# Counting stage of a graph network: pairs of 64-row matmuls of 125 columns become one matmul of 128 rows and 250 columns over a half-zero operand

## What was changed

Each pair of matmuls (node n of the lower half, node n of the upper half, 64 rows by 125 columns each) becomes one matmul of 128 rows and 250 columns. `hot_code` gets twice the columns: the lower 64 partitions carry their codes in columns 0 to 124 and zeros in 125 to 249, the upper 64 partitions the reverse. GpSimd writes the zeros once at the start of the stage; VectorE writes each half's codes with an instruction of its own over 64 partitions, and the two instructions stand apart in its program. The counts of a unit lie in PSUM as four areas of 256 columns, node by node, and the eviction reads them in that order.

```diff
-        hot_code = sb("hot_code_b", [P, 2, OH // RUN, C, RUN], HF)
+        hot_code = sb("hot_code_b", [P, 2, OH // RUN, 2 * C, RUN], HF)
...
+            @block.gpsimd
+            def _(pool):
+                for k in range(2):
+                    for half in range(2):
+                        pool.memset(hot_code[half * KB:half * KB + KB, k, :, (1 - half) * C:(1 - half) * C + C, :], 0.0) \
+                            .then_inc(blanked, 1)
...
-                def make_hot(t, k, to, codes, n):
+                def make_hot(t, k, to, codes, n, rows=slice(0, P)):
                     wait(dve, used, units_before(t) + (k - 1) * FOURS)
-                    shape = [P, OH // RUN, n, RUN]
-                    dve.tensor_tensor(to[:, k], count_to[:, 0:n, :].unsqueeze(1).broadcast_to(shape),
-                                      codes[:, bass.ds(t, 1), k * OH:k * OH + OH].rearrange("p o (g i) -> p (o g) i", i=RUN)
+                    shape = [rows.stop - rows.start, OH // RUN, n, RUN]
+                    dve.tensor_tensor(to[rows, k], count_to[rows, 0:n, :].unsqueeze(1).broadcast_to(shape),
+                                      codes[rows, bass.ds(t, 1), k * OH:k * OH + OH].rearrange("p o (g i) -> p (o g) i", i=RUN)
                                       .unsqueeze(2).broadcast_to(shape), ALU.is_equal).then_inc(hot, 1)
+
+                def make_hot_code(t, k, half):
+
+                    make_hot(t, k, hot_code[:, :, :, half * C:half * C + C, :], code_t, C, slice(half * KB, half * KB + KB))
...
-                        make_hot(t, 1, hot_code, code_t, C)
+                        make_hot_code(t, 1, 0)
+                        make_hot_code(t, 1, 1)
...
                     if behind:
                         add(t - 1, 1)
+                    if ahead:
+                        make_hot_code(t + 1, 0, 0)
+                    if behind:
                         sum_relation(t - 1, 1 - e, 3)
                         add(t - 1, 2)
-                    if has(t, -1):
-                        make_hot(t + 1, 0, hot_code, code_t, C)
+                    if ahead:
+                        make_hot_code(t + 1, 0, 1)
...
-                    act.activation(batch[:, e, 0:n, :, at:at + 4],
-                                   banks[:, area:area + n * 512].rearrange("p (h n c) -> p h c n", h=n, c=P)[:, :, 0:C, :],
+                    counts = banks[:, area:area + 1024].rearrange("p (n c) -> p n c", c=256)[:, :, 0:n * C]
+                    act.activation(batch[:, e, 0:n, :, at:at + 4], counts.rearrange("p n (h c) -> p h c n", h=n),
                                    ACT.Copy).then_inc(evicted, 1)
...
                     if v == 0:
-                        pe.wait_ge(hot, t * 4 + (k * 2 + 2))
+                        if isinstance(t, int) and t == 0:
+                            pe.wait_ge(blanked, k * 2 + 2)
+                        pe.wait_ge(hot, t * 6 + (k * 3 + 3))
                     wait(pe, evicted, units_before(t) + (x - 1))
                     for n in range(4):
-                        for half in range(halves(t)):
-                            rows, at = slice(half * KB, half * KB + KB), x % 2 * 1024 + half * 512 + n * P
-                            g, i = (v * 4 + n) // RUN, (v * 4 + n) % RUN
-                            last = pe.matmul(banks[:, at:at + C], hot_low[rows, k, g, :, i], hot_code[rows, k, g, :, i],
-                                             start=True, stop=True)
+                        at = x % 2 * 1024 + n * 256
+                        g, i = (v * 4 + n) // RUN, (v * 4 + n) % RUN
+                        last = pe.matmul(banks[:, at:at + 2 * C], hot_low[:, k, g, :, i], hot_code[:, k, g, :, i],
+                                         start=True, stop=True)
                     last.then_inc(used, 1)
```

More of the change, by code:

```diff
@@ L630, in adjacency_and_first_layer @@
         of_rel = batch[:, 1].rearrange("p h c n -> p (h c n)")[:, 0:R * T * KB].rearrange("p (r t k) -> p r t k", r=R, t=T)
-        hot, used, evicted, vec, counted = (sem(n) for n in ("hot", "used", "evicted", "vec", "counted"))
+        blanked, hot, used, evicted, vec, counted = (sem(n) for n in ("blanked", "hot", "used", "evicted", "vec", "counted"))
         store = [sem(f"store{e}") for e in range(2)]
@@ L756, in one_pass @@
                 def one_pass(t, e):
-                    here = has(t, 0)
+                    here, behind, ahead = has(t, 0), has(t, 1), has(t, -1)
                     if here:
@@ L763, in one_pass @@
                     if here:
-                        make_hot(t, 1, hot_code, code_t, C)
+                        make_hot_code(t, 1, 0)
+                        make_hot_code(t, 1, 1)
                     if isinstance(t, int) and t == 0:
                         count()
-                    behind = has(t, 1)
                     if behind:
@@ L786, in _ @@
                 make_hot(0, 0, hot_low, low_t, P)
-                make_hot(0, 0, hot_code, code_t, C)
+                make_hot_code(0, 0, 0)
+                make_hot_code(0, 0, 1)
                 passes(dve, one_pass)
```

## The computation

```python
h = jnp.maximum(_layernorm(x, axis=-1), 0.0)
x = x + _L0_gnn_ref(h, edge_index, edge_type_5, L0_gnn_weights, L0_gnn_roots, L0_gnn_biases)
...
def _rgcn_conv(h, src, dst, edge_types, W, root, bias):
    seg = dst * R + edge_types                       # R = 5
    msg = h[src]
    sums = jax.ops.segment_sum(msg, seg, num_segments=N_NODES * R)
    sums = sums.reshape(N_NODES, R, -1)
    cnt = jax.ops.segment_sum(jnp.ones((src.shape[0],), h.dtype), seg, num_segments=N_NODES * R).reshape(N_NODES, R, 1)
    mean = sums / jnp.maximum(cnt, 1.0)
    return jnp.einsum('nrd,rde->ne', mean, W) + h @ root + bias
```

## Baseline

| what | value |
|---|---|
| time, median of 3 (lowest, highest) | 3386.01 us (3385.23, 3391.57) |
| profiled execution: its time, its span | 3389.34 us, 3387.2 us |
| TensorE busy in the whole span | 1929.3 us (57%) |
| count matmuls, from first to last start | 119.4 to 947.4 us |
| VectorE busy, window 450 to 900 us | 247.90 of 450 us |
| ScalarE busy, window 450 to 900 us | 232.03 of 450 us |
| one pass (start of a pass's `hot_low` to that of the next) | 33.8 us |

### Its profile

The page is one execution under the profiler, slowest core; times in us unless marked ns, Lnnn a source line. Parts: engine busy times, 40 slices in busy tenths (PEclk is TensorE's granted clock), DMA queues, the critical chain, the costliest instruction groups (busy, mean ns, idle before and its releaser), DMA issues. The chain is left out here.

```text
span 3387.2 us, 52835 instructions
## 1 busy us (share of the span) xinstructions
PE 1929.3 (57%) x16662; PEld 1170.2 (35%) x16662; DVE 1917.5 (57%) x9265; ACT 847.3 (25%) x1810; POOL 1021.3 (30%) x1086
## 2 busy tenths in 40 slices
PE   2799999999979999999968798000000000000000
PEld 1477677777745555455544454000000000000000
DVE  7655555555524444011125422168988888889885
ACT  1355555555410000010100101022222222222321
POOL 6000000000000000500000003677777777777751
PEclk8799999999989999999989899555555555555555
DMA  3142424242468885988858267322222222222110
GB/s 104 51 175 116 174 116 174 116 174 116 174 242 282 273 272 176 334 279 271 272 177 288 65 227 270 89 55 54 55 54 55 54 55 54 55 55 54 52 39 14
DMA packets 271036, 484.00 MB, mean 143 GB/s; under 512 B 29120, under 2 KB 239934, under 8 KB 264454
## 3 DMA queue, kind: packets, MB, share of 16 engines
q1 hardware_dynamic: 232310, 409.22, 34.4%
q0 software_dynamic: 34624, 70.83, 8.1%
q10 hardware_dynamic: 3920, 2.03, 0.2%
HBM read 354.49 MB, written 127.54 MB: 142 GB/s over the span
## 5 line engine op out<-in xcount | busy, mean ns | idle before, releaser
L1307 PE MATMUL bank<-l_slot,parts 128*128 128x512 f16 (+1 forms) x4550 | 905.4, 358 | 42.4 <-DMA l_slot<-adj 24.0
L1660 POOL DMA_INDIRECT g_ring<-table,g_source x764 | 725.1, 949 | 262.5 <-issue 243.8
L1307 PEld LDWEIGHTS bank<-l_slot,parts 128*128 128x128 f16 x4550 | 400.4, 99 | 487.9 <-DMA l_slot<-adj 24.5
L802 ACT ACTIVATE b_batch<-bank 128x1000 f16<-128x1000 f32 (+1 forms) x400 | 393.9, 987 | 422.0 <-PE bank L841 422.0
L841 PE MATMUL bank<-b_hot_code_b,b_hot_low_b 64*128 64x125 f16 x3136 | 435.4, 407 | 1.7 <-ACT b_batch L802 1.7
L855 PE MATMUL bank<-b_batch,parts 128*128 128x128 f16 (+1 forms) x6250 | 407.1, 219 | 2.0 <-issue 2.0
L855 PEld LDWEIGHTS bank<-b_batch,parts 128*128 128x128 f16 x6250 | 345.2, 98 | 149.7 <-issue 149.3
L1470 POOL CAST place_i<-place 128x25 int32<-128x25 f32 x1 | 0.2, 207 | 1252.6 <-POOLq L84 1252.6
L1722 ACT ACTIVATE parts<-g_ring,g_c 128x128 f32<-128x128 f32 x764 | 227.4, 386 | 412.0 <-DVE g_c L1880 412.0
L1414 DVE SCALAR_TENSOR_TENSOR l_acc<-bank,rcnt,l_acc 128x128 f32<-128x128 f32 x200 | 56.9, 344 | 424.9 <-PE bank L1318 424.9
L1347 ACT ACTIVATE l_sums<-bank,unscales 128x512 f32<-128x512 f32 (+1 forms) x91 | 57.6, 633 | 949.5 <-PE bank L1307 949.5
(11 more groups left out here) (296 smaller groups left out, 2167.5 us busy)
## 6 DMA issues: line engine op xcount, KB each, us to landing
l_slot<-adj SPq DMA_DIRECT2D x60, 1664.0 KB, 7.2
adj<-b_batch SPq DMA_DIRECT2D x49, 2000.0 KB, 6.9
l_slot<-adj SPq DMA_DIRECT2D x60, 1536.0 KB, 6.8
l_slot<-sum_adj SPq DMA_DIRECT2D x18, 1664.0 KB, 9.0
l_slot<-sum_adj SPq DMA_DIRECT2D x18, 1536.0 KB, 9.4
sum_adj<-b_total SPq DMA_DIRECT2D x49, 400.0 KB, 11.5
g_ring<-table,g_source POOLq DMA_INDIRECT x764, 2.5
l_column<-sum_adj SPq DMA_DIRECT2D x6, 1664.0 KB, 12.3
```

Source lines behind the costliest of these rows:

```text
L802: act.activation(batch[:, e, 0:n, :, at:at + 4], banks[:, area:area + n * 512].rearrange("p (h n c) -> p h c n", h=n, c=P)[:, :, 0:C, :], ...
L1307: one = pe.matmul(bank, now[:, a, part, :], slot[hb % slots][:, 0:n, (a - a0) * NB:(a - a0 + 1) * NB], start=(k == 0 and a == 0 and part = ...
L1660: pool.indirect_dma_start(l.ring[:, k, t, :], None, table, bass.IndirectOffsetOnAxis(l.source[:, k, t:t + 1], 0)) \
```

## Measured

Run time went up by 7.9%.

The program takes 3653.5 us (median of 4 runs, 3650.38 to 3658.36) against 3387.16 us before: 1.0786 times, 95% interval 1.0767 to 1.0804, or 266 us more. The profiled execution of the changed kernel has a span of 3648.6 us. In it lines 841, 855, 697 and 802 of before are 857, 871, 704 and 818.

The account below looks back on a forecast made before the run. The prediction took TensorE, busy all of the time from 450 to 900 us, to bound the stage. Merged matmuls add 365 us and the first pass about 2: 3386 + 367 = 3753 us, between 3700 and 3785, slower with chance 0.88.

Parts of the forecast that it names:

- That the pairs already ran together: Count matmuls on TensorE: the two of a pair run at the same time, so halving their number saves nothing by itself.
- The strongest rival: Count matmuls: 0.23 us belongs to 64 rows, not columns; 400 units give back some 190 us, 3195 us; chance of faster 0.1.
- That the distance between columns is the slow part: Count matmuls: columns 16 bytes apart stream at 1.86 ns each, against 0.44 ns in contiguous matmuls of 128 columns.
- the sum: Whole program: 3386 + 367 = 3753 us, from 365 us of merged count matmuls and about 2 us more.
- 0.91 us more for each unit: Count matmuls: each merged one takes about 0.46 us, 0.23 more than a pair; 16 units in 25 tiles add 365 us.
- The small terms: First pass of the stage: waiting for blanking and a second code instruction adds about 2 us.

## Looking back

### Why the direction was right and the size was not

**The main cause.** The change is slower because every node's matmul now streams 250 columns where two matmuls of 125 had streamed at the same time, on different rows, and because these columns lie 16 bytes apart and are slow. With everything of the change in place but the second 125 columns (the upper half's counts are left out), the program took 3304.35 us; with them it takes 3653.5 us. So 1600 times 125 columns, in which half of the rows hold only the zeros that the merge needs, cost 349 us, 0.218 us a matmul, on TensorE, which is busy all of the time in this stage. It takes both: with neighbouring columns streamed instead (other numbers are counted then) the merged form took 3135.74 us and the pairs 3149.06 us, one time each, so in these two runs the second 125 columns cost no more than the merge gave back.

**That the pairs already ran together: right.** The prediction read it from the last tile, which has one half only and whose bursts of four 64-row matmuls took 1.03 us, as long as eight in the other tiles (1.04 us). So merging could save no streaming time. The strongest rival, that 64-row matmuls are slow by themselves and four merged ones fast, is ruled out from both sides: the merged ones take 1.77 us a burst, and with neighbouring columns the old pairs take 0.40 us.

**That the distance between columns is the slow part: right, and shown.** With neighbouring elements streamed instead, a merged matmul fell from 0.445 to 0.11 us and the program from 3653.5 to 3136 us (one time), or, with the old pairs, from 3391 to 3149 us (one time). A column costs 1.78 ns at 16 bytes' distance and 0.44 ns side by side. The Trainium skill, "SBUF — State Buffer", section "Door 1: The DMA port swizzle", says that SBUF has lines of 16 bytes and that each access that crosses to a new line pays a penalty. These runs agree for the moving operand of a matmul, and put the price at 1.3 ns a column.

**The step that failed: the sum had no term for what the merge gives back.** The prediction took 0.91 us more for each unit (a burst that counts four nodes of each half), 365 us for the 400 units (by its own 0.91 it is 364), as if everything in a burst of pairs other than streaming would stay. It forecast 3753 us, with 3700 as the lower end. The columns came out close to that, 349 us (a merged matmul costs 0.445 us, not 0.46). But the rest of the change is worth -86 us: with 128 rows and 125 columns the program is that much faster than the kernel before, measured beside it at 3390.68 us. Those 86 us are most of the 100 us between forecast and measurement. A burst of four and the 17 aggregation matmuls behind it took 0.88 + 0.97 us there, against 1.04 + 1.05 before: 0.24 us a burst, and 15 bursts in each of 24 passes make 86 us. The rows for it were there and were not used: a burst of four pairs took 1.04 us, four steps of 0.23 us are 0.92, and 17 aggregation matmuls took 1.05 us before the next burst, where 17 steps of 0.056 us are 0.95. The prediction carried those 0.2 us along as a fixed cost.

**What the 0.2 us are.** They belong to the change between 64 rows and 128 rows. Where a burst of 64-row matmuls begins or ends, the first weight load (PEld) starts with its matmul; where all have 128 rows, it starts ahead, under the matmuls before. The first aggregation behind a burst, in the changed kernel (0.44 us ahead) and in the kernel before (at the same time):

```profile
610.30 0.12 PEld L871 LDWEIGHTS bank<-b_batch,parts 128*128 128x128 f16 x1 [0.31 <-issue]
610.74 1.13 PE L871 MATMUL bank<-b_batch,parts 128*128 128x128 f16 x17
```
```profile
508.53 0.95 PEld L855 LDWEIGHTS bank<-b_batch,parts 128*128 128x128 f16 x17 [0.41 <-issue]
508.53 1.12 PE L855 MATMUL bank<-b_batch,parts 128*128 128x128 f16 x17
```

With the old pairs, two units back to back and thus 168 fewer bursts, the program took 3351.64 us, 39 us or 0.23 us a burst less than before, with the places of the counts in PSUM as they were. With the merged matmuls, two units back to back, a burst took 3.54 us, twice 1.77, so there was nothing to save where all have 128 rows. It is not the number of instructions: the last tile's bursts of four took as long as those of eight. The Trainium skill, "TensorEngine Tiling (Array Packing)", section "Key Properties", says that a change of the tiling mode drains TensorE. The loads and these runs agree; that it is a drain, and not only a load that may not be pulled ahead, no run here tells apart.

**The small terms.** The stage holds nearly all of it: from the first count matmul to the last are 828.0 us before, 743.2 us with 128 rows and 125 columns, and 1092.9 us with the whole change. What VectorE's two code instructions and GpSimd's zeros cost, 2 us in the prediction, no run measures alone; it is inside the -86 us. What is seen of it is small: the first count matmul started at 120.0 us instead of 119.4, and TensorE stayed the engine that sets the pass.

### What to carry to other kernels

Two matmuls on different rows of the array that already overlap cost one; merging them into one block-diagonal matmul doubles the streamed columns, so look first for a place where one of the two runs alone and compare the lengths. Price a matmul by the distance of its moving columns in SBUF before counting its rows or instructions: here 16 bytes cost four times as much as neighbours. And when one form replaces another, add up the steps of a burst and compare with the distance to the next burst: what is left over, here 0.2 us of 2.1, is the cost of switching forms, and it may go with the change.

### What the runs showed of the hardware that was not expected

The rate of columns 16 bytes apart does not follow TensorE's clock. In the first pass of the changed kernel, which has count matmuls alone, the windows show the granted clock at 0.50 (1.2 GHz); it is the third number from the right:

```profile
120.00:125.00 5.00, 5.00 (x13) 1.70 (x12) 4.97 (x6) 2.01 (x2) 2.83 (x1) 0.92 0.00 0
125.00:130.00 5.00, 5.00 (x13) 1.60 (x12) 4.83 (x6) 2.92 (x3) 0.00 (x0) 0.50 0.00 0
130.00:135.00 5.00, 5.00 (x12) 1.61 (x11) 2.70 (x6) 2.63 (x4) 0.00 (x0) 0.50 0.00 0
...
152.13:153.81 1.68, 1.68 (x17) 1.68 (x16) 1.65 (x2) 1.00 (x1) 0.00 (x0) 0.50 1.02 438
```

Its 72 matmuls there lie in one row of the timeline:

```profile
119.97 32.34 PE L857 MATMUL bank<-b_hot_code_b,b_hot_low_b 128*128 128x250 f16 x72
152.13 1.89 PE L871 MATMUL bank<-b_batch,parts 128*128 128x128 f16 x16
153.81 1.96 PE L857 MATMUL bank<-b_hot_code_b,b_hot_low_b 128*128 128x250 f16 x4
```

Less the 0.62 us of the last one that is 0.447 us from one to the next, against 0.445 at 1.00, while 16 aggregation matmuls there take 1.68 us to the next burst (153.81 - 152.13) against 0.91 at 1.00 (from 622.15 to 623.06 us). And the clock fell although TensorE was never idle by the profile: in that pass after count matmuls alone, and in the run with bursts of eight merged matmuls, whose granted clock was 0.83 in the mean from 450 to 900 us and which took 162 us more than the changed kernel. A TensorE that the profile shows as busy is not sure of its clock where it streams such columns.
